# A decoder layer on one core: the causal mask moves from TensorE to VectorE, and part of the pair's work is put in another order

### What does this kernel compute?

```python
q = rope(heads(x @ W_q.T + b_q))          # 16 heads of 16
k = rope(heads(x @ W_k.T + b_k))
v = heads(x @ W_v.T + b_v)
scores = einsum('bhtd,bhsd->bhts', q, k)
probs = softmax((scores + causal_mask) / sqrt(16))
x = layernorm(x + (probs @ v) @ W_o.T + b_o)          # first norm
# cross attention with the context, both ways, mixed by a gate
x = layernorm(x + gate * char2sub + (1 - gate) * sub2char)   # second norm
# rms norm, router softmax over 16 experts, top 512 tokens of each expert,
# two expert products with gelu, weighted sum of the experts, third norm
```

### What was edited?

The mask products and the bf16 identity are gone. VectorE reads the scores out of the bank, adds the mask, writes the negated masked scores to SBUF and accumulates their minimum, one instruction for each of the four heads; a small memset stands ahead of each group of four. The exponentials read SBUF in place of PSUM, and the bank is free when VectorE has done with it. The scaling of the first norm goes from VectorE to GpSimd, whose root for the first sequence is moved behind other work. The first norm's statistics of the first sequence go one step later. The biases of the next pair's queries and keys, and one bias of the values, go from the start of a pass to the end of the one before, between the second norm and the rms rows. The router's small operations take both sequences at once. The context is loaded ahead of the second half of x, and GpSimd's gate end goes behind the rope sums.

```diff
@@ sync
                 load_x(sp, i + 2, 0)
-                load_x(sp, i + 2, 1)
                 if exists(i - 1):
                     need(sp, xscores_done, G * (i - 1))
                     sp.dma_start(cT_raw[:], ...)
+                load_x(sp, i + 2, 1)
@@ gpsimd
+                need(pool, kept, g)
+                need(pool, x1T_done, g)
+                need(pool, rstd1_made, n + 1)
+                hold_pool(pool, 1 + j)
+                pool.tensor_scalar(x1[:, j], pre1[:, j], mv1[:, j, 0:1], rstd1[:, j], ALU.subtract, ALU.mult).then_inc(x1_ready, 1)
...
-                norm1_root(i - 1, 0)
                 rope_products_of(i + 1, 0)
                 rope_sums(i + 1, 0)
                 split_x(i + 1, 1)
+                norm1_root(i - 1, 0)
                 split_context(i - 1)
-                gate_ends(i - 2, 0)
                 norm1_root(i - 1, 1)
                 rope_products_of(i + 1, 1)
                 rope_sums(i + 1, 1)
+                gate_ends(i - 2, 0)
                 gate_ends(i - 2, 1)
@@ tensor, scores
-                need(pe, probs_ready, u - 1)
+                need(pe, max_ready, u - 1)
...
-                pe.matmul(bank[t % 2][:], ident_bf[:], mask[:].rearrange("p h k -> p (h k)"), start=True, stop=False)
...
-                                     kstack[:, j, :, tile, :], start=False, stop=(k == 1))
+                                     kstack[:, j, :, tile, :], start=True, stop=True)
@@ scalar, exponentials
-                need(act, probsT_done, u - 3)
                 need(act, max_ready, u + 1)
...
-                    last = act.activation(probs_a[:, t, h], bank[t % 2][:, h * T:(h + 1) * T], ACT.Exp,
+                    last = act.activation(probs_a[:, t, h], probs_a[:, t, h], ACT.Exp, scale=-1.0,
                                           bias=nmax[:, UNITS * j + t, h:h + 1])
@@ vector, maxima
                 need(dve, probs_ready, u - 7)
+                need(dve, probsT_done, u - 3)
                 need(dve, scores_ready, u + 1)
-                dve.tensor_reduce(out=nmax[:, UNITS * j + t], in_=bank[t % 2][:].rearrange("p (h k) -> p h k", h=HU),
-                                  axis=AX_X, op=ALU.max, negate=True).then_inc(max_ready, 1)
+                hold_dve(dve, 1 + UNITS * j + t)
+                last = None
+                for h in range(HU):
+                    last = dve.tensor_tensor_reduce(probs_a[:, t, h], bank[t % 2][:, h * T:(h + 1) * T], mask[:], -1.0, -2.0 * MASKED,
+                                                    ALU.add, ALU.min, nmax[:, UNITS * j + t, h:h + 1])
+                last.then_inc(max_ready, 1)
@@ vector, body
-                    if s == 0:
-                        qk_out(i + 1, 0)
-                        values_out(i - 2, 0, 0)
...
-                        for j in range(G):
-                            router_maximum(i - 3, j)
+                        router_maximum(i - 3)
...
                     if s == 0:
                         values_out(i - 2, 1, 0)
-                        norm1_stats(i - 1, 0)
                         cross_maxima(i - 2, 0)
                     if s == 1:
                         normalise_heads(i - 1, 1)
                         cross_maxima(i - 2, 1)
-                        norm1(i - 1, 0)
+                        norm1_stats(i - 1, 0)
...
-                        for j in range(G):
-                            router_probs(i - 3, j)
+                        router_probs(i - 3)
                         v_out(i + 1, 0)
-                        norm1(i - 1, 1)
...
                         for j in range(G):
                             norm2(i - 2, j)
+                        values_out(i - 1, 0, 0)
+                        qk_out(i + 2, 0)
                         for j in range(G):
                             rms_norm(i - 2, j)
```

More of the change, by code:

```diff
@@ L106, in decoder_attention @@
         ident = sb("ident", [P, P])
-        ident_bf = sb("ident_bf", [P, P], BF16)
-        mask = sb("mask", [P, HU, T], BF16)
+        mask = sb("mask", [P, T])
         minus_half = sb("minus_half", [P, 1])
         eps_col = sb("eps_col", [P, 1])
-        pool_pad = sb("pool_pad", [1, 1])
-        dve_pad = sb("dve_pad", [1, 1])
+        pool_pad = sb("pool_pad", [1, 1 + G])
+        dve_pad = sb("dve_pad", [1, 1 + G * UNITS])
         xT_raw = sb("xT_raw", [P, DC, GT])
@@ L216, in decoder_attention @@
         pool1 = sem("pool1")
-        rstd1_ready = sem("rstd1_ready")
+        rstd1_made = sem("rstd1_made")
         x1_ready = sem("x1_ready")
@@ L270, in decoder_attention, with hold_dve, hold_pool @@
         lgT_stored = sem("lgT_stored")
[L272 to L278, removed]
+        def hold_dve(dve, place=0):
+            dve.memset(dve_pad[:, place:place + 1], 0.0)
+        def hold_pool(pool, place=0):
+            pool.tensor_tensor(pool_pad[:, place:place + 1], eps_col[0:1, :], eps_col[0:1, :], ALU.add)
         block = ctx.enter_context(nc.Block())
@@ L284, in decoder_attention @@
         LATER_LOADS = ((bo[:], "bo"), (bxv[:, :, 0:D], "bxv"), (bg[:], "bg"), (nw[:], "nw"), (br[:], "br"), (bx[:], "bx"), (wr[:], "wr"))
-        N_FIXED = 10
+        N_FIXED = 9
         FIRST_PARTS = 2
@@ L396, in body @@
                         n = G * (i - 3) + j
-                        need(sp, row_ready, n + 1)
+                        need(sp, row_ready, i - 2)
                         sp.dma_start(rows_dram[:, bass.ts(n, 1), :], row[:, j:j + 1, :]).then_inc(row_stored[j], 16)
@@ L414, in _ @@
             pool.memset(ident[:], 0.0).then_inc(pool_step, 1)
-            pool.memset(ident_bf[:], 0.0).then_inc(pool_step, 1)
             pool.memset(mask[:], 0.0).then_inc(pool_step, 1)
             pool.memset(v_aug[:], 0.0).then_inc(pool_step, 1)
-            pool.wait_ge(pool_step, 4)
-            for t in (ident, ident_bf):
+            pool.wait_ge(pool_step, 3)
+            for t in (ident,):
                 pool.affine_select(out=t[:], in_=t[:], compare_op=ALU.not_equal, fill=1.0, base=0,
@@ L423, in _ @@
             pool.affine_select(out=mask[:], in_=mask[:], compare_op=ALU.is_ge, fill=MASKED, base=0,
-                               pattern=[[0, HU], [-1, T]], channel_multiplier=1).then_inc(consts, 1)
+                               pattern=[[-1, T]], channel_multiplier=1).then_inc(consts, 1)
             pool.memset(v_aug[:, :, :, HD:HD + 1], 1.0).then_inc(consts, 1)
@@ L505, in norm1_root @@
                 need(pool, pool1, n + 1)
-                pool.tensor_tensor(rstd1[:, j], rstd1[:, j], minus_half[:], ALU.pow).then_inc(rstd1_ready, 1)
+                pool.tensor_tensor(rstd1[:, j], rstd1[:, j], minus_half[:], ALU.pow).then_inc(rstd1_made, 1)
+                need(pool, kept, g)
[3 more added lines that the diff above has]
+                pool.tensor_scalar(x1[:, j], pre1[:, j], mv1[:, j, 0:1], rstd1[:, j], ALU.subtract, ALU.mult).then_inc(x1_ready, 1)
             def norm2_roots(g):
@@ L602, in transpose_qk @@
                     need(pe, v_ready, G * g)
-                    need(pe, lg_step, G * (g - 3))
+                    need(pe, lg_step, g - 3)
                 else:
@@ L853, in router_T @@
                     return
-                need(pe, lg_step, G * (g + 1))
+                need(pe, lg_step, g + 1)
                 if exists(g + 4):
@@ L1066, in router_exponentials @@
                 n = G * g + j
-                need(act, row_ready, n - 1)
-                need(act, lmax_ready, n + 1)
+                need(act, row_ready, g)
+                need(act, lmax_ready, g + 1)
                 act.activation(lexp[:, j], lg[:, j], ACT.Exp, bias=lmax[:, j], accum_out=lsum[:, j]).then_inc(lexp_ready, 1)
@@ L1207, in norm1_stats @@
                 dve.bn_stats(stats[:, 0], pre1[:, j]).then_inc(stats1, 1)
-                need(dve, rstd1_ready, n - 1)
+                need(dve, x1_ready, n - 1)
                 need(dve, stats1, n + 1)
@@ L1211, in norm1_stats @@
                 dve.bn_aggr(mv1[:, j], stats[:, 0]).then_inc(var1_ready, 1)
[L1213 to L1221, removed]
             def x1T_low(g):
@@ L1322, in rms_norm, with router_maximum @@
                 dve.scalar_tensor_tensor(row[:, j, 0:D], x2[:, j], rrms2[:, j], nw[:], ALU.mult, ALU.mult).then_inc(xn_ready, 1)
-            def router_maximum(g, j):
+            def router_maximum(g):
                 if not exists(g):
                     return
-                n = G * g + j
-                need(dve, lexp_ready, n - 1)
+                both = [P, G, E]
+                need(dve, lexp_ready, G * g)
                 need(dve, lgT_done, g)
                 need(dve, lg_done, G * (g + 1))
-                dve.tensor_tensor(lg[:, j], bank[5][:, D + j * E:D + (j + 1) * E], br[:], ALU.add).then_inc(lg_step, 1)
-                need(dve, lg_step, n + 1)
-                dve.tensor_reduce(out=lmax[:, j], in_=lg[:, j], axis=AX_X, op=ALU.max, negate=True).then_inc(lmax_ready, 1)
@@ L1335, in router_probs @@
-            def router_probs(g, j):
```

(11 more changed lines are left out.)

### What did one profiled run look like?

One profiled execution on the slowest core, in us unless ns is written; L12 is line 12 of the kernel. 1 busy time (PEld: TensorE's weight loads), 2 busy tenths in 40 slices (PEclk: granted clock), 3 DMA queues, 4 the chain that ended last, 5 costly groups with the idle time before them and its releaser, 6 DMA issues. The chain is left out here.

```text
span 1806.1 us, 42605 instructions
## 1 busy us (share of the span) xinstructions
PE 1560.4 (86%) x12826; PEld 1393.9 (77%) x12826; DVE 1415.0 (78%) x3454; ACT 958.3 (53%) x2610; POOL 1070.7 (59%) x1467
## 2 busy tenths in 40 slices
PE   5899999999999999999999999743559999999860
PEld 4788988888888888888888888633448888888750
DVE  4688888888888888888888887668858777777745
ACT  2566657666666666666666666300334334334417
POOL 4566666656766666665666663300078888888743
PEclk9999999999999999999999999968779999999985
DMA  5424333443333433333343342010045544544438
GB/s 184 134 87 128 115 108 114 116 122 105 121 117 97 126 113 112 109 117 124 95 129 113 104 117 74 31 35 0 4 141 140 135 117 125 133 134 121 111 53 343
DMA packets 152994, 203.22 MB, mean 113 GB/s; under 512 B 27936, under 2 KB 130208, under 8 KB 147184
## 3 DMA queue, kind: packets, MB, share of 16 engines
q1 hardware_dynamic: 136880, 176.88, 31.2%
q0 software_dynamic: 14336, 17.35, 5.7%
q10 hardware_dynamic: 1728, 8.39, 1.1%
HBM read 134.28 MB, written 68.26 MB: 112 GB/s over the span
## 5 line engine op out<-in xcount | busy, mean ns | idle before, releaser
L937 ACT ACTIVATE probs_a<-bank,nmax 128x128 f32<-128x128 f32 x1024 | 298.5, 400 | 13.8 <-DVE nmax L1167 11.4
L1940 PE MATMUL cbank<-xeT,w 128*128 128x512 f32 x768 | 200.7, 421 | 25.1 <-ACT h_full L2005 22.3
L2005 ACT ACTIVATE h_full<-cbank,b 128x512 f32<-128x512 f32 x128 | 88.3, 690 | 243.3 <-PE cbank L1940 188.5
L1940 PEld LDWEIGHTS cbank<-xeT,w 128*128 128x128 f32 x768 | 153.2, 203 | 67.4 <-ACT h_full L2005 28.1
L1957 PE MATMUL cbank<-w,h 128*128 128x256 f32 x1536 | 184.2, 280 | 0.6 <-DVE h L2057 0.6
L1957 PEld LDWEIGHTS cbank<-w,h 128*128 128x128 f32 x1536 | 181.1, 188 | 1.8 <-DVE h L2057 1.0
L1167 DVE TENSOR_REDUCE nmax<-bank 128x4 f32<-128x512 f32 x256 | 174.4, 681 | 7.6 <-PE bank L626 6.2
L641 PE MATMUL bank<-ident,probs_a 128*128 128x128 f32 x1024 | 153.7, 273 | 0.8 <-ACT probs_T L947 0.7
L626 PE MATMUL bank<-kstack,qstack 128*128 128x256 f32 x512 | 150.6, 375 | 0.0
L641 PEld LDWEIGHTS bank<-ident,probs_a 128*128 128x128 f32 x1024 | 122.2, 141 | 13.5 <-ACT probs_T L947 1.2
L1892 POOL DMA_INDIRECT x_rows<-y,scatter_rows x64 | 106.3, 1662 | 24.7 <-issue 16.7
(11 more groups left out here) (259 smaller groups left out, 4430.0 us busy)
## 6 DMA issues: line engine op xcount, KB each, us to landing
qk_halves<-qkT SPq DMA_DIRECT2D x64, 512.0 KB, 3.0
w_raw<-in_w SPq DMA_DIRECT2D x32, 1024.0 KB, 4.9
qstack<-qk_halves SPq DMA_DIRECT2D x192, 128.0 KB, 2.8
kstack<-qk_halves SPq DMA_DIRECT2D x384, 64.0 KB, 2.8
normed_rows<-row SPq DMA_DIRECT2D x64, 136.0 KB, 1.9
xT_raw<-in_xT SPq DMA_DIRECT2D x64, 128.0 KB, 2.4
xb<-in_x SPq DMA_DIRECT2D x32, 256.0 KB, 2.7
cT_raw<-in_cT SPq DMA_DIRECT2D x32, 256.0 KB, 3.3
```

The source lines that it names most:

```text
L937: last = act.activation(probs_a[:, t, h], bank[t % 2][:, h * T:(h + 1) * T], ACT.Exp, bias=nmax[:, UNITS * j + t, h:h + 1])
L1940: last = pe.matmul(bank[m % 2][:], w1[:, k, a, c, m * P:(m + 1) * P], xeT[:, b, c, :], start=(s == 0 and c == 0), stop=(s == 2 and c == DC ...
L2005: act.activation(h_full[:, m % 2], bank[m % 2][:], ACT.Gelu, bias=b1[:, k, m:m + 1]).then_inc(gelu_ready, 1)
```

### What were the times without the change?

| | before |
|---|---|
| time, median of 3 runs | 1810.06 us (1809.41 to 1818.85) |
| profiled execution: its time, its span | 1808.07 us, 1806.1 us |
| PE busy | 1560.4 us (86%) |
| PEld busy | 1393.9 us (77%) |
| DVE busy | 1415.0 us (78%) |
| ACT busy | 958.3 us (53%) |
| POOL busy | 1070.7 us (59%) |
| DVE reductions for the maxima (L1167) | 256, 174.4 us, mean 681 ns |
| PE mask products (L622) | 256, 97.5 us, mean 381 ns |
| ACT exponentials (L937) | 1024, 298.5 us, mean 400 ns |

### Faster or slower?

The edit saved 0.59% of the run time.

The changed kernel took 1800.84 us (median; 1796.46 to 1811.04) against 1812.15 us for the kernel before on the same chip: a ratio of 0.9941, 95% interval 0.9918 to 0.9964. It is about 11 us faster.

The account below looks back on a forecast made before the run. TensorE was taken to set the attention loop's pace, with VectorE becoming as tight; of 56 us freed on TensorE two thirds were given away to waits, leaving a 20 us gain: 1790 us, range 1755 to 1835 us.

Parts of the forecast that it names:

- the mask products lie on the path that sets the end: Attention loop: TensorE sets the pace, so dropping mask products, 0.22 us a unit, frees 56 us for 256 units.
- a unit of maxima grows by 0.5 to 0.9 us: VectorE's maxima in attention: four accumulating reductions and a memset replace one reduction, adding 135 to 235 us in all.
- the joined router operations save 20 us: Router's small operations on VectorE: taking both sequences at once gives back perhaps 20 us of VectorE time.
- the first norm's scaling gives back 58 us: First norm: moving 64 scalings, up to 1.26 us each, off VectorE gives it back some 58 us.
- GpSimd has room: Attention loop: GpSimd, busy 247.5 us in 400, can take on about 1 us more for each sequence.
- VectorE becomes as tight as TensorE: Steady loop: VectorE grows net by 55 to 155 us against 153 us of slack; the two engines wait for each other.
- two thirds of the 56 us are given away: Attention loop: waits in program order between VectorE and TensorE take two thirds of the freed time, leaving 20 us gain.

### Why was the prediction right or wrong?

The direction was right and the size half of the forecast: 1790 us was predicted, 1800.84 us measured, a gain of 11 us instead of 20. The mechanism was wrong, and that the sum came out on the right side of zero is luck: the step that was to give the gain gives a loss, and a part that was put at nothing gives more than the gain.

- **The main cause of the measured outcome** is the move of the two biases on VectorE ahead of the rms rows, less what the mask's move costs. With the biases moved alone the kernel before took 1788.69 us, ratio 0.9893, by itself about twice the gain of the whole change. They fill a wait of 0.97 us a pass in which VectorE stood still for GpSimd's roots, and they take away TensorE's wait of 0.6 us a pass for the bias of queries and keys; the pass went from 34.83 to 34.14 us. All parts of the change but the mask's move gave together no more than that (1789.73 us, 34.16 us a pass), and the mask's move on top of them took 11 us back. The prediction put no price on the order of the biases, although the trace of before has both waits: only the work that moves between engines was summed, and not what moves in the order.
- **The step that failed: that the mask products lie on the path that sets the end, so that their 56 us count.** The size was about right (0.19 us a unit in the mean, 49 us), the path was not. With the mask moved alone the kernel took 1830.71 us, 1.0% slower than before; with the mask put back in the changed kernel it took 1789.73 us, 11 us less than the changed kernel. And one product of the same size put back for TensorE alone cost 12 us of some 50. TensorE at 97% busy looked like the limit, but it had VectorE's replies in its program order, and VectorE's extra 0.25 us a unit lengthened those: ScalarE's waits for the maxima went from 11.4 to 40.1 us in all.
- **That a unit of maxima grows by 0.5 to 0.9 us** was too high. It grew by 0.25 us (0.845 against 0.598 us, medians), 63 us in all. An accumulating reduction of 128 columns with its read takes 0.21 us from start to start, the read's 0.08 us within that step. Had the estimate been right, the loss would presumably have been larger. The Trainium skill, in "VectorE: DVE Perf Modes", section "Two Vector instructions with no wait between them", says that an operation that writes out its accumulator is two instructions; the trace agrees, with 1024 main instructions of 285 ns and a read of 82 ns behind each.
- **That the joined router operations save 20 us** isn't borne out at their place, but they weren't tried alone. The joined multiplication of 32 columns stood 1.75 us, and from the reciprocal to the value bias it was 1.97 us after against 1.71 us before in the mean. GpSimd's new order came with it: with that order and the operations not joined it was 3.75 us. With both scalings given to ScalarE the changed kernel took 1782.88 us, 18 us less.
- **That the first norm's scaling gives back 58 us, and that GpSimd has room:** with the scaling and GpSimd's order changed alone the kernel took 1847.91 us, 2.1% slower. GpSimd's busy share did have room, but its rope products came to lie on VectorE's small SBUF operations, one of which stood 2.18 us, and by program order the value bias and ScalarE's copies came late. That this chain is the cause was read from the trace and not shown by a run of its own; in the bundle without the mask's move the loss isn't seen (1789.73 us).
- **That VectorE becomes as tight as TensorE, and two thirds of the 56 us are given away:** VectorE came to 354.3 us of 400 and TensorE to 385.6 us, so VectorE isn't full even now. It grew by 9 us in 400, some 26 us over the loop, and not by 55 to 155 us. What paces the changed kernel is a loop through several engines in which VectorE's late stretches count: taking the router's two multiplications, one of which stood 1.75 us, off VectorE gave 18 us. The share given away was a guess.

### What carries over to other kernels?

A product taken off an engine that is 97% busy can be worth nothing, as here, when what takes its place lies ahead of that engine's next wait: run the move by itself in each direction before it is bundled with others. Read the short waits of the busiest engine, with what ends them; an instruction moved into a gap of the engine that ends them gave here more than the work moved between engines. When work goes to GpSimd, look in the timeline at which VectorE operations on SBUF it will run beside, not at its busy share.

### What did the runs show of the hardware?

A VectorE multiplication of 16 or 32 columns on SBUF tensors took about 0.2 us where it started as a GpSimd product ended (0.18 us and 0.22 us, right behind the long ones), and stood 1.75 and 2.18 us when two GpSimd products of 1.28 us followed each other; each time it ended 0.05 us behind the second one. It did not get in between the two. The Trainium skill, "SBUF — State Buffer", section "Who interferes with whom", says that VectorE and GpSimd share a port pair, given to one of them for a whole instruction; the trace agrees, and adds that here one VectorE operation waited through two. The reductions out of PSUM with the mask from SBUF showed no such stall: 285 ns in the mean over 1024, none over 294 ns.

The four transposes of the probabilities took 0.44 us from start to next start ahead of the bf16 mask product and 0.35 us ahead of the score products, so that at this step 0.09 us of the 0.21 us that the mask cost TensorE stood in the step ahead of it. Why is open.
